# Two gates' "one plus" on VectorE, the first group's gate bias on GpSimd, and a new call order, in an attention and RWKV kernel

## The edit

Three things. First, gatep of both groups (add one, cap, on a 128x512 tile) goes from GpSimd's list to VectorE's. Second, for group 0 the bias product ggb no longer goes through the projection: a new function gateb adds ggb to the gated tile on GpSimd after gate(0, m), wo1(0, m) waits for it and starts its bank afresh, and wob(0, m), which was 4 matmuls in all, is gone; group 1 keeps wob. varg(0, m) now starts its own bank region. Third, the call lists of all four engines are in a new order.

```diff
 
             def varg(i, m):
                 pe.wait_ge(S["sqg"], 2 * i + m + 1)
-                mm(of_bank(T[i], 3, m), C["mean8"], tile(T[i]["sq2"], m), False, True).then_inc(S["varg_mm"], 1)
+                mm(of_bank(T[i], 3, m), C["mean8"], tile(T[i]["sq2"], m), i == 0, True).then_inc(S["varg_mm"], 1)
...
             def wo1(i, m):
 
-                pe.wait_ge(S["yg"], 2 * i + m + 1)
+                pe.wait_ge(S["ygp"], m + 1) if i == 0 else pe.wait_ge(S["yg"], m + 3)
                 for c in range(2):
                     last = mm(T[i]["bank"][3 - m][:, E:2 * E], tile(T[i]["xhg"], m)[:, c * P:(c + 1) * P],
-                              W["woo"].rearrange("p (c n) -> p c n", c=2)[:, c, :], False, c == 1)
+                              W["woo"].rearrange("p (c n) -> p c n", c=2)[:, c, :], i == 0 and c == 0, c == 1)
                 last.then_inc(S["wo1_mm"], 1)
 
...
-            warm(0, 5); v_proj(0); k_proj(0); q_proj(0); k_proj(1); qk(0, 0, 0); qk(0, 0, 1); q_proj(1)
-            tr(0, 0, 0); qk(0, 1, 0); qk(0, 1, 1); tr(0, 0, 1); v_proj(1); qk(0, 2, 0); qk(0, 2, 1)
-            tr(0, 1, 0); pv(0, 0); tr(0, 1, 1); qk(0, 3, 0); qk(0, 3, 1); tr(0, 2, 0); qk(1, 0, 0); qk(1, 0, 1)
-            tr(0, 2, 1); pv(0, 1); tr(0, 3, 0); qk(1, 1, 0); qk(1, 1, 1); pv(0, 2); tr(0, 3, 1); tr(1, 0, 0)
-            qk(1, 2, 0); pv(0, 3); qk(1, 2, 1); tr(1, 0, 1); wo(0, 0); wo(0, 1); centerw(0); tr(1, 1, 0)
-            qk(1, 3, 0); tr(1, 1, 1); pv(1, 0); tr1(0, 0); tr(1, 2, 0); qk(1, 3, 1); tr1(0, 1); pv(1, 1)
-            tr(1, 2, 1); w1mm(0); tr(1, 3, 0); pv(1, 2); tr(1, 3, 1); w2mm(0, 0); w2mm(0, 1); w2mm(0, 2)
-            w2mm(0, 3); pv(1, 3); w2mm(0, 4); wo(1, 0); dec1(0); wo(1, 1); v1mm(0); k1mm(0); r1mm(0); tr1(1, 0)
-            dec2(0); tr1(1, 1); vrep(0, 0); w1mm(1); vrep(0, 1); gmm(0); w2mm(1, 0); w2mm(1, 1); w2mm(1, 2)
-            w2mm(1, 3); vrep(0, 2); w2mm(1, 4); v1mm(1); vrep(0, 3); dec1(1); k1mm(1); r1mm(1); dec2(1)
-            vrep(1, 0); rukmm(0); vrep(1, 1); gmm(1); vrep(1, 2); acc(0, 0); acc(0, 1); vrep(1, 3); wob(0, 0)
-            wob(0, 1); varg(0, 0); varg(0, 1); rukmm(1); wob(1, 0); wob(1, 1); wo1(0, 0); acc(1, 0); acc(1, 1)
-            tr2(0, 0); varg(1, 0); wo1(0, 1); varg(1, 1); fkmm(0, 0); wo1(1, 0); wo1(1, 1); tr2(0, 1)
-            frmm(0, 0); fvmm(0, 0); tr2(1, 0); frmm(0, 1); tr2(1, 1); fkmm(0, 1); fkmm(1, 0); frmm(1, 0)
-            frmm(1, 1); fkmm(1, 1); fvmm(0, 1); fvmm(1, 0); fvmm(1, 1)
+            warm(0, 5); k_proj(0); v_proj(0); q_proj(0); v_proj(1); k_proj(1); qk(0, 0, 0); qk(0, 0, 1)
+            q_proj(1); qk(0, 1, 0); tr(0, 0, 0); qk(0, 1, 1); tr(0, 0, 1); qk(0, 2, 0); pv(0, 0); qk(0, 2, 1)
+            tr(0, 1, 0); qk(0, 3, 0); tr(0, 1, 1); qk(0, 3, 1); qk(1, 0, 0); tr(0, 2, 0); pv(0, 1); tr(0, 2, 1)
+            qk(1, 0, 1); qk(1, 1, 0); tr(0, 3, 0); pv(0, 2); tr(0, 3, 1); qk(1, 1, 1); qk(1, 2, 0); tr(1, 0, 0)
+            pv(0, 3); qk(1, 2, 1); tr(1, 0, 1); wo(0, 0); wo(0, 1); tr(1, 1, 0); centerw(0); qk(1, 3, 0)
+            tr(1, 1, 1); pv(1, 0); tr(1, 2, 0); qk(1, 3, 1); tr1(0, 0); tr1(0, 1); pv(1, 1); tr(1, 2, 1)
+            w1mm(0); tr(1, 3, 0); pv(1, 2); tr(1, 3, 1); w2mm(0, 0); w2mm(0, 1); w2mm(0, 2); w2mm(0, 3)
+            pv(1, 3); w2mm(0, 4); wo(1, 0); wo(1, 1); dec1(0); v1mm(0); k1mm(0); r1mm(0); tr1(1, 0); dec2(0)
+            tr1(1, 1); vrep(0, 0); w1mm(1); vrep(0, 1); gmm(0); w2mm(1, 0); w2mm(1, 1); vrep(0, 2); w2mm(1, 2)
+            w2mm(1, 3); w2mm(1, 4); v1mm(1); dec1(1); vrep(0, 3); k1mm(1); r1mm(1); rukmm(0); dec2(1)
+            vrep(1, 0); gmm(1); acc(0, 0); vrep(1, 1); acc(0, 1); vrep(1, 2); varg(0, 0); varg(0, 1)
+            vrep(1, 3); rukmm(1); wo1(0, 0); wob(1, 0); acc(1, 0); acc(1, 1); wob(1, 1); tr2(0, 0); varg(1, 0)
+            wo1(0, 1); varg(1, 1); fkmm(0, 0); wo1(1, 0); wo1(1, 1); tr2(0, 1); frmm(0, 0); fvmm(0, 0)
+            tr2(1, 0); frmm(0, 1); tr2(1, 1); fkmm(0, 1); fkmm(1, 0); frmm(1, 0); frmm(1, 1); fkmm(1, 1)
+            fvmm(0, 1); fvmm(1, 0); fvmm(1, 1)
...
+            def gatep(i):
+                one_plus(i, "ge", T[i]["gg"], "ge1")
+
...
-            k_ev(0); kbdf(0, 0); v_ev(0); softmax(0, 0, 0); softmax(0, 0, 1); softmax(0, 1, 0)
-            softmax(0, 1, 1); k_ev(1); softmax(0, 2, 0); softmax(0, 2, 1); kbdf(1, 0); o_ev(0, 0)
-            softmax(0, 3, 0); softmax(0, 3, 1); softmax(1, 0, 0); softmax(1, 0, 1); o_ev(0, 1); v_ev(1)
-            softmax(1, 1, 0); softmax(1, 1, 1); o_ev(0, 2); softmax(1, 2, 0); o_ev(0, 3); softmax(1, 2, 1)
-            residual0(0, 0); spread0(0, 0); ugf(0, 0); residual0(0, 1); x0f(0, 0); spread1(0, 0); spread0(0, 1)
-            ugf(0, 1); normal1(0, 0); x0f(0, 1); spread1(0, 1); o_ev(1, 0); normal1(0, 1); softmax(1, 3, 0)
-            softmax(1, 3, 1); shift1(0); o_ev(1, 1); xxxp(0); xxgp(0); o_ev(1, 2); mixes(0, 0); mixes(0, 1)
-            o_ev(1, 3); mixes(0, 2); add_x0(0); residual0(1, 0); spread0(1, 0); decp(0); ugf(1, 0)
-            residual0(1, 1); spread0(1, 1); x0f(1, 0); ugf(1, 1); x0f(1, 1); spread1(1, 0); spread1(1, 1)
-            normal1(1, 0); normal1(1, 1); outer(0, 0); scan(0, 0); xxgp(1); xxxp(1); outer(0, 1); shift1(1)
-            mixes(1, 0); mixes(1, 1); mixes(1, 2); outer(0, 2); ggate(0); scan(0, 1); outer(0, 3); decp(1)
-            scan(0, 2); scan(0, 3); outer(1, 0); bonusf(0); scan(1, 0); outer(1, 1); scan(1, 1); outer(1, 2)
-            ggate(1); scan(1, 2); outer(1, 3); xhgf(0, 0); scan(1, 3); gate(0, 0); bonusf(1); receive(1, 3)
-            res2(0, 0); spread2(0, 0); xhgf(0, 1); normal2(0, 0); gate(0, 1); xhgf(1, 0); xhgf(1, 1)
-            shift2(0, 0); mixk(0, 0); res2(0, 1); gate(1, 0); spread2(0, 1); gate(1, 1); mixr(0, 0)
+            k_ev(0); v_ev(0); kbdf(0, 0); k_ev(1); kbdf(1, 0); softmax(0, 0, 0); softmax(0, 0, 1)
+            softmax(0, 1, 0); softmax(0, 1, 1); softmax(0, 2, 0); v_ev(1); softmax(0, 2, 1); o_ev(0, 0)
+            softmax(0, 3, 0); softmax(0, 3, 1); softmax(1, 0, 0); o_ev(0, 1); softmax(1, 0, 1)
+            softmax(1, 1, 0); o_ev(0, 2); softmax(1, 1, 1); softmax(1, 2, 0); o_ev(0, 3); softmax(1, 2, 1)
+            residual0(0, 0); spread0(0, 0); residual0(0, 1); ugf(0, 0); spread0(0, 1); ugf(0, 1); x0f(0, 0)
+            spread1(0, 0); x0f(0, 1); spread1(0, 1); normal1(0, 0); normal1(0, 1); o_ev(1, 0); softmax(1, 3, 0)
+            softmax(1, 3, 1); o_ev(1, 1); shift1(0); xxxp(0); o_ev(1, 2); xxgp(0); mixes(0, 0); mixes(0, 1)
+            o_ev(1, 3); mixes(0, 2); add_x0(0); residual0(1, 0); spread0(1, 0); residual0(1, 1); spread0(1, 1)
+            decp(0); ugf(1, 0); x0f(1, 0); spread1(1, 0); ugf(1, 1); x0f(1, 1); spread1(1, 1); normal1(1, 0)
+            normal1(1, 1); outer(0, 0); scan(0, 0); xxgp(1); xxxp(1); outer(0, 1); shift1(1); gatep(0)
+            mixes(1, 0); mixes(1, 1); outer(0, 2); mixes(1, 2); scan(0, 1); decp(1); outer(0, 3); ggate(0)
+            scan(0, 2); scan(0, 3); outer(1, 0); bonusf(0); scan(1, 0); gatep(1); outer(1, 1); scan(1, 1)
+            xhgf(0, 0); outer(1, 2); ggate(1); gate(0, 0); scan(1, 2); outer(1, 3); scan(1, 3); bonusf(1)
+            receive(1, 3); res2(0, 0); spread2(0, 0); xhgf(0, 1); normal2(0, 0); gate(0, 1); xhgf(1, 0)
+            xhgf(1, 1); shift2(0, 0); mixk(0, 0); res2(0, 1); gate(1, 0); spread2(0, 1); gate(1, 1); mixr(0, 0)
             normal2(0, 1); res2(1, 0); spread2(1, 0); res2(1, 1); spread2(1, 1); shift2(0, 1); normal2(1, 0)
             mixr(0, 1); mixk(0, 1); rgatep(0, 0); normal2(1, 1); shift2(1, 0); mixk(1, 0); mixr(1, 0)
-            shift2(1, 1); rgatep(0, 1); mixr(1, 1); mixk(1, 1); rgatep(1, 0); rgatep(1, 1); rkf(0, 0)
+            shift2(1, 1); mixr(1, 1); rgatep(0, 1); mixk(1, 1); rgatep(1, 0); rgatep(1, 1); rkf(0, 0)
             rkf(0, 1); rkf(1, 0); rkf(1, 1); outf(1, 1)
...
-            q_ev(0); eye(0); q_ev2(0); expo(0, 0, 0); expo(0, 0, 1); pt_ev(0, 0, 0); eye(1); q_ev2(1)
-            pt_ev(0, 0, 1); expo(0, 1, 0); expo(0, 1, 1); q_ev(1); pt_ev(0, 1, 0); expo(0, 2, 0); rcpf(0, 0)
...
-            rsqrt0(1, 1); v1f(0); k1f(0); rsqrt1(1, 0); rsqrt1(1, 1); r1f(0); xn1f(1, 0); xn1f(1, 1); wf(0)
-            xxxe(1); xxge(1); xxxf(1); ge(0); xxgf(1); mixb(1, 3); gatef(0); dece(1); v1f(1); mixb(1, 4)
-            decf(1); k1f(1); r1f(1); wf(1); ge(1); gatef(1); gatew(0); squareg(0, 0); squareg(0, 1); gatew(1)
-            rsqrtg(0, 0); rsqrtg(0, 1); rsqrt2(0, 0); squareg(1, 0); squareg(1, 1); xn2f(0, 0); rsqrtg(1, 0)
-            rsqrtg(1, 1); rsqrt2(0, 1); kkf(0, 0); xn2f(0, 1); rsqrt2(1, 0); rsqrt2(1, 1); rexp(0, 0)
-            xn2f(1, 0); rgatef(0, 0); xn2f(1, 1); rexp(0, 1); kkf(0, 1); rgatef(0, 1); kkf(1, 0); rexp(1, 0)
-            rexp(1, 1); kkf(1, 1); rgatef(1, 0); rgatef(1, 1)
+            q_ev(0); eye(0); q_ev2(0); expo(0, 0, 0); q_ev2(1); expo(0, 0, 1); pt_ev(0, 0, 0); expo(0, 1, 0)
+            pt_ev(0, 0, 1); eye(1); q_ev(1); expo(0, 1, 1); pt_ev(0, 1, 0); rcpf(0, 0); pt_ev(0, 1, 1)
...
```

(43 more changed lines are left out.)

## The program it belongs to

```python
# cross attention, 32 heads of 8, 8 key/value heads
x = layernorm(softmax(q @ k.T * scale + mask) @ v @ Wo + bo + x) * gamma + beta
# RWKV time mixing
xn = ln(x, ln1_w, ln1_b); sx = token_shift(xn, state[1])
xxx = tanh((xn + sx * maa_x) @ maa_w1)              # 5 low-rank mixes
x5 = xn + sx * (maa_stack + xxx @ maa_w2)
w = exp(-exp(time_decay + tanh(x5[1] @ decay_w1) @ decay_w2))
r, k, v = x5[3] @ Wr.T, x5[0] @ Wk.T, x5[2] @ Wv.T
g = silu(x5[4] @ Wg.T)
for t in range(64):                                  # s: heads x 8 x 8
    out[t] = r[t] @ (u * k[t] v[t] + s);  s = k[t] v[t] + w[t] * s
att = group_norm(out) * gn_w + gn_b
x = x + att * g @ Wo.T                               # att * g = xhat * (gn_w * g) + gn_b * g
# channel mixing
xn2 = ln(x, ln2_w, ln2_b); sx2 = token_shift(xn2, state[0])
rr = sigmoid((xn2 + sx2 * ffn_maa_r) @ ffn_Wr.T)
kk = relu((xn2 + sx2 * ffn_maa_k) @ ffn_Wk.T) ** 2
x = x + rr * (kk @ ffn_Wv.T)
```

## Where the time went without the edit

| | before |
|---|---|
| median of 3 timed runs | 126.12 us (125.99 to 126.27) |
| profiled execution, its own time | 126.58 us |
| its span on the slowest core (core 4) | 124.8 us (all cores 122.9 to 124.8) |
| PE busy | 113.8 us (91%) |
| DVE busy | 94.8 us (76%) |
| ACT busy | 78.2 us (63%) |
| POOL busy | 58.9 us (47%) |
| chain that ended last | PE 37%, DVE 29%, POOL 9%, ACT 9%, DMA 6% |
| POOL gatep (L1151) in that chain | 2% |
| granted TensorE clock, core 4 | 0.986 |

### Its profile

How to read it: one execution, slowest core, us unless ns; L and a number is a source line. 1 busy time by engine, 2 the same in 40 slices (tenths; PEclk the granted TensorE clock), 3 DMA queues, 4 the chain that set the end, 5 groups by cost and what they waited for, 6 DMA issues and landing times.

```text
span 124.8 us, 2427 instructions; the slowest of 8 cores (122.9 to 124.8 us)
## 1 busy us (share of the span) xinstructions
PE 113.8 (91%) x874; PEld 76.5 (61%) x874; DVE 94.8 (76%) x188; ACT 78.2 (63%) x198; POOL 58.9 (47%) x66
## 2 busy tenths in 40 slices
PE   6998999999999899799999959898888987999990
PEld 5673766554676587578765636584424843776970
DVE  0023878999889892589839999697999998899642
ACT  0408399658867896976892970464139904778970
POOL 8007195890000000089187999299999930000051
PEclk9999999999999999999999995999999999999999
DMA  4889998000000000000000000000000000000013
GB/s 95 227 249 318 392 308 319 37 0 5 0 3 3 5 0 5 0 0 0 0 8 0 0 0 0 0 0 0 0 5 3 0 3 0 0 0 5 0 42 126
DMA packets 3484, 6.73 MB, mean 54 GB/s; under 512 B 1040, under 2 KB 1936, under 8 KB 3216
## 3 DMA queue, kind: packets, MB, share of 16 engines
q1 hardware_dynamic: 2880, 6.17, 15.3%
q10 hardware_dynamic: 592, 0.41, 1.2%
HBM read 6.05 MB, written 0.52 MB: 53 GB/s over the span
## 4 chain that ended last, share of the span: by engine, by line
PE 37%; DVE 29%; POOL 9%; ACT 9%; DMA 6%; issue 6%; ACTq 1%; DVEq 0%; POOLq 0%
PE bank L283 33%; DMA cst<-consts 6%; POOL wide L1163 6%; DVE wide L752 4%; DVE mx L631 4%; DVE wide L635 3%; DVE wide L743 3%; DVE stat L654 3%; PE bank L346 2%; POOL small L1151 2%; DVE mid L694 1%; DVE mid L682 1%; DVE mid L788 1%; DVE mid L774 1%; POOL mid L1179 1%
## 5 line engine op out<-in xcount | busy, mean ns | idle before, releaser
L283 PE MATMUL bank<-mid,w_sb 128*128 128x256 f32 (+3 forms) x160 | 28.7, 370 | 2.7 <-issue 0.8
L283 PEld LDWEIGHTS bank<-mid,w_sb 128*128 128x128 f32 (+2 forms) x160 | 21.8, 190 | 10.3 <-issue 4.7
L1181 POOL TENSOR_TENSOR mid<-mid,xn 128x512 f32<-128x512 f32 x8 | 9.8, 1235 | 26.0 <-DVE mid L720 25.7
L752 DVE TENSOR_TENSOR_SCAN wide<-bank,wide 128x512 f32<-128x512 f32 x16 | 18.5, 1205 | 0.3
L1163 POOL TENSOR_TENSOR wide<-small,wide 128x1024 f32<-128x1024 f32 x7 | 16.3, 2360 | 0.7 <-DVE wide L752 0.7
L283 PE MATMUL bank<-wide 128*128 128x512 f32 x32 | 16.0, 608 | 0.6 <-ACT wide L860 0.5
L283 PE MATMUL bank<-w_sb,mid 128*128 128x256 f32 x64 | 15.6, 384 | 0.4 <-DVE mid L770 0.3
L283 PEld LDWEIGHTS bank<-w_sb,mid 128*128 128x128 f32 x64 | 11.6, 190 | 3.1 <-ACT mid L961 0.8
L631 DVE TENSOR_REDUCE mx<-bank 128x8 f32<-128x512 f32 x16 | 10.9, 684 | 3.2 <-PE bank L283 3.1
L743 DVE TENSOR_TENSOR wide<-small,bank 128x1008 f32<-128x1008 f32 x8 | 9.5, 1190 | 4.4 <-PE bank L283 4.4
L635 DVE TENSOR_TENSOR wide<-bank,mx 128x512 f32<-128x512 f32 x16 | 11.1, 691 | 1.1
(11 more groups left out here) (110 smaller groups left out, 199.4 us busy)
## 6 DMA issues: line engine op xcount, KB each, us to landing
w_sb<-w SPq DMA_DIRECT2D x1, 1536.0 KB, 14.2
w_sb<-w SPq DMA_DIRECT2D x1, 1120.0 KB, 10.9
small<-cT SPq DMA_DIRECT2D x2, 256.0 KB, 5.1
small<-xT SPq DMA_DIRECT2D x2, 256.0 KB, 6.6
w_sb<-w SPq DMA_DIRECT2D x2, 256.0 KB, 7.3
xb<-xtok SPq DMA_DIRECT2D x2, 256.0 KB, 9.8
out<-mid SPq DMA_DIRECT2D x4, 128.0 KB, 1.7
rowv_sb<-rowv SPq DMA_DIRECT2D x1, 384.0 KB, 8.8
```

Of the source, the lines that this page charges most:

```text
L283: return nc.tensor.matmul(out, lhsT, rhs, start=start, stop=stop, skip_group_check=True)
L752: v.tensor_tensor_scan(column(T[i]["a"], j), T[i]["bank"][0][:, :], column(T[i]["a"], j), 0.0, ALU.mult, ALU.add).then_inc(S["s"], 1)
L1181: g.tensor_tensor(seqs(T[i]["mix"][n]), seqs(T[i]["mix"][n]), now(T[i]["xn1"][:, :]), ALU.add)\
```

## Expected

VectorE was taken to set the pace from about 86 us to 117 us. The terms -1.8 + 0.8 + 0.3 - 0.2 = -0.9 us gave 125.2 us, with 124.0 to 126.7 us in 8 of 10 cases.

## On the chip

Change in run time: +1.2%.

The changed kernel took 127.97 us (median of 5 runs, 126.62 to 128.20) against 126.12 us before (5 runs, 125.99 to 126.52). One execution of the five, the 127.97 us one, which is also the profiled one, is left out of the ratio, as the cores of one die ran slower in it than those of the other, and so is one of 128.77 us further down. The ratio is 1.0115, 95% interval 1.0059 to 1.0172: about 1.2% slower, well apart from the 125.2 us that was forecast and outside its range (124.0 to 126.7).

What follows compares the result with a forecast made beforehand.

Steps and rivals of the forecast that it cites:

- The four removed matmuls: Group 0's bias matmuls on PE, claimed to lie where PE waits for VectorE: worth nothing directly.
- The gaps of VectorE that could be won: VectorE's waits for PE before outer products at 79.09 and 85.75 us, stalls near 99 us: 1.8 of 3.2 us closed.
- One plus on VectorE: Work moved from GpSimd to VectorE for both gates: estimated 0.4 us each, 0.8 us added.
- The bias addition of tile 1: GpSimd's addition between gate and projection, 0.73 us a tile, some 0.5 us of slack: gives back about 0.3 us.
- The opening: Group 1's key expansion and bias leave the softmax stretch (1.7 us of VectorE work), mostly lost again: 0.2 us gained.
- The way to a slower kernel that was named: GpSimd's state rows and bonus weights delay the second key expansion, stalling PE and VectorE 1.3 us: 127.0 us; slower overall 0.26.

Runs made afterwards that it cites:

- the structure alone in the old order: Kernel before, old call order, with one plus of both gates on VectorE, group 0's bias added on GpSimd and its four products gone: 129.09 us, ratio 1.0220.

## Afterwards

### Why the prediction was wrong

The forecast was 125.2 us, faster; measured were 127.97 us, 1.2% slower (interval 0.6 to 1.7%). The main cause of the outcome is the clock of TensorE. The change left TensorE idle for 4.9 us between 89 and 101 us (1.8 us before, on a core whose clock stays up). On two of eight cores the granted clock fell during the last of these gaps and stood at 0.50 just when the state sums of group 1 (acc) and the next projection ran: 3.64 + 2.08 us of work, where a core at full clock needs 1.07 + 1.06 + 1.13. Those cores end 2.2 us later, and a launch is as slow as its slowest core. With seven unused products in the idle stretches, and all else as in the change, the clock stayed up on all cores of the profile and the kernel took 125.97 us against 125.98 us before (ratio 0.9997, 0.9976 to 1.0017). So the clock is the whole measured loss, to within 0.2%, and that is shown, not argued. Which core falls when, with the same gaps on all of them, stays open.

Point by point:

- "The four removed matmuls lie where PE waits for VectorE and are worth nothing directly." This is the step that failed worst. Their work was worth nothing; their being there was worth something, together with the early sums that filled the same stretch. Against the kernel before, the ratio went from 1.0115 to 1.0043 (126.59 us) with four unused products put back alone, where the intervals still overlap, and to 0.9997 (125.97 us) with seven spread over the gaps, where they do not. TensorE at half clock is the mechanism that the forecast did not have at all, though a fall of it stood in the page of before: a 5 in its clock line, and core 4 at 0.986 with 124.8 us while the others had 0.997 to 1.000 and 122.9 to 123.8 us. The Trainium skill, page "TensorE: Matmul & The Clock Gate", section "What's actually happening", says that "the default state is throttled, and activity releases the throttle"; the traces agree in that 0.50 stands behind idle stretches and 1.00 where they were filled, though three of the eight cores had the same idle time and stayed at 1.00.
- The gaps of VectorE that could be won, 1.35 + 0.85 + about 1 us, of which 1.8 us were booked. This step failed too, and it alone turned the sign. The gaps were read on core 4, the slowest of the execution, which had run at half clock from about 74 to 78 us. On core 5 of the same execution the first gap does not exist and the second is 0.60 us; core 4 needed 38.45 us from the first outer product to the first residual, seven cores 36.76 us. The real term was about 0.3 us net: the stretch grew by 0.6 us although 0.9 us of work was added. With 0.3 in place of 1.8 the forecast's own sum is +0.6 us, slower.
- One plus on VectorE, put at 0.8 us: 0.33 + 0.57 = 0.9 us from start to start. Right.
- The bias addition of tile 1, put at 0.3 us: 0.2 us. With the bias back in the projection the stretch between the residuals (0, 1) and (1, 0) went from 2.57 to 2.39 us. The size was right; the place was one residual further on, as the residual of tile (0, 1) itself came no later (4.47 us behind the first, 4.48 before).
- The opening, put at 0.2 us: the first outer product starts 0.4 us earlier (means over the cores of one execution each, 64.75 and 64.34 us, which differ by up to 1.3 us from core to core, so the size is loose; the five other traces with the new order have means of 64.16 to 64.28 us, so it is rather 0.5 us). What in the opening won it was not tested.
- The way to a slower kernel that was named, GpSimd held up by a load ahead of the second key expansion: GpSimd waited 2.49 us for the load and began the two expansions at 16.23 us (2.04 us for both), but the score product that needs the first of them came at 19.08 us, behind a transpose that had waited for ScalarE, so nothing waited for GpSimd, and the opening as a whole got shorter. The reason named for "slower" was not the one that came. Its price of 127.0 us does not add up either: 126.12 us and a stall of 1.3 us make 127.4 us, and more with the new work that the forecast had counted.

Without the clock the sum is 0.6 + 0.2 - 0.4 = +0.4 us, or +0.3 us with the opening of the other traces. The kernel with seven products showed no such difference (0.9997, at most 1.0017, which is 0.2 us); a part of it may be that the kernel before loses time to the clock too, with one core at 0.986 in 4 of the 22 executions compared there. Either way it was no gain that the measurement can show.

Parts of the change lean on each other. With the new order alone (one plus on GpSimd, bias through the projection) the kernel took 129.91 us, with the structure alone in the old order 129.09 us, against 127.97 us for the whole; the ratio to the kernel before is 1.0296 (1.0243 to 1.0349) in the first, clearly worse than the whole change, and 1.0220 (1.0162 to 1.0278) in the second, whose interval just touches. In the first, the gate of group 0's first tile took 2.20 us instead of 0.41 as GpSimd was at work beside it; in the second, VectorE stood 0.93 us for the gate's exponential and TensorE 3.27 us behind it. In both the clock fell on all eight cores. What removing the four products does in the otherwise unchanged old order stays open: the run meant for it brought that wait of its own.

### What to carry to other kernels

A matrix product that is off the critical path is not free to take away: before removing or moving one, add up how long TensorE idles around it, and look at what it has to do next; here 4.9 us of idle time ahead of the sums cost 2.2 us on the cores that were struck. Compare the cores before reading any gap: when the slowest core has a lower mean clock than its neighbours, the gaps are read on a core whose clock stayed up, and the slow one tells what a fall of the clock costs. To test a suspicion of this kind, fill the idle stretches with unused products sized so that they end before the next real one is due; here 7 were right, and 15 held up the sums by 1 us.

### What the runs showed of the hardware

- In the changed kernel the clock fell to 0.50 though TensorE never idled longer than 1.9 us at a time ahead of it. In the profiled execution it fell on cores 6 and 7 at about 99.5 and 99.9 us, behind gaps of 0.24, 1.49 and 1.31 us and in the one of 1.87 us, and on cores 1, 2 and 4 at 93 to 95 us, behind 0.24 and 1.49 us; on cores 0, 3 and 5, with the same gaps, it did not fall. On core 4 of the kernel before it fell at about 74.4 us behind gaps of 0.48 and 0.80 us, and on the seven other cores not. Between 89 and 101 us it fell on no core of the profiled executions with 1.8 us of idle time (before the change) or 1.9 us (with seven products). So more idle time went with more falls in these traces, but it does not tell which core falls.
- Which cores are struck, and when, differs between cores that run the same list: in one execution three cores were low around 92 to 101 us, where only idle time was stretched (37.38 us to the residual, as elsewhere), two from 100 to 107 us, where it cost 2.2 us, and three not at all. So one kernel gives 128.20 us in one run and 126.62 us in the next.
- In these rows a VectorE instruction with both inputs in SBUF did not run beside GpSimd's: gate(0, 0), 0.41 us alone, took 2.20 us (94.14 to 96.34) with a GpSimd instruction from 93.71 to 96.06 us in the kernel with the new order alone, and 0.78 us (94.01 to 94.79) with one from 92.14 to 94.49 us, where group 0's bias went through the projection. Both times it ended 0.3 us behind GpSimd's. The Trainium skill, page "SBUF — State Buffer", section "Who interferes with whom", calls the port pair that the two engines share an exclusive lock; these rows agree. A wait in GpSimd's list, such as the 2.56 us of gateb(0, 0) for the gate, can so be worth more than it costs. VectorE's one plus, with one input, also took longer beside GpSimd: 0.65 us for group 1, with GpSimd busy from 83.51 to 90.71 us, and 0.41 us for group 0, with GpSimd idle.
